# Which engine makes which batch's scale and shift rows in an AdaLN block

**Trace summary.** The page is one execution under the profiler, slowest core; times in us unless marked ns, Lnnn a source line. Parts: engine busy times, 40 slices in busy tenths (PEclk is TensorE's granted clock), DMA queues, the critical chain, the costliest instruction groups (busy, mean ns, idle before and its releaser), DMA issues.

```text
span 475.6 us, 7302 instructions
## 1 busy us (share of the span) xinstructions
PE 447.3 (94%) x2208; PEld 358.7 (75%) x2208; DVE 336.0 (71%) x681; ACT 140.9 (30%) x301; POOL 132.0 (28%) x161
## 2 busy tenths in 40 slices
PE   4999998599999988995999999999999999999997
PEld 1677777486888876764778888888888888888886
DVE  6778888986335454689787787787878777876553
ACT  1735554224333331353022122202220221222110
POOL 0134444531453464234412012201220120122111
PEclk9999999999999997998999999999999999999999
DMA  7999000000200000420010110011011101100001
GB/s 289 388 387 352 1 0 0 0 1 8 83 0 0 0 0 0 140 82 17 29 45 1 44 44 22 22 44 44 3 42 44 44 1 44 44 23 38 8 23 45
DMA packets 14575, 28.52 MB, mean 60 GB/s; under 512 B 1120, under 2 KB 1376, under 8 KB 14560
## 3 DMA queue, kind: packets, MB, share of 16 engines
q1 hardware_dynamic: 14560, 28.34, 16.7%
HBM read 24.14 MB, written 4.19 MB: 60 GB/s over the span
## 4 chain that ended last, share of the span: by engine, by line
PE 77%; DVE 11%; POOL 5%; issue 3%; ACT 2%; DMA 1%; SPq 0%; POOLq 0%; DVEq 0%; ACTq 0%
PE bank L991 28%; PE bank L1120 7%; PE bank L1121 6%; PE bank L1137 5%; PE bank L1152 5%; PE bank L1146 5%; PE bank L1147 5%; PE bank L976 3%; DVE h L691 3%; PE bank L1159 3%; PE bank L1042 2%; POOL var_eps L333 2%; PE bank L1074 1%; PE bank L1127 1%; PE bank L1099 1%
## 5 line engine op out<-in xcount | busy, mean ns | idle before, releaser
L333 POOL TENSOR_SCALAR var_eps<-mean_var 128x1 f32<-128x1 f32 x32 | 17.0, 532 | 216.4 <-DVE mean_var L682 216.1
L991 PE MATMUL bank<-w_hi,hT_hi 128*128 128x512 f32 x192 | 57.4, 422 | 0.0
L1120 PE MATMUL bank<-wa_hi,hT_hi 128*128 128x512 f32 x128 | 54.5, 426 | 0.1
L991 PE MATMUL bank<-w_hi,hT_lo 128*128 128x512 f32 x192 | 52.1, 394 | 0.8 <-DVE hT_lo L696 0.8
L991 PE MATMUL bank<-w_lo,hT_hi 128*128 128x512 f32 x192 | 52.6, 396 | 0.1
L1121 PE MATMUL bank<-wa_lo,hT_hi 128*128 128x512 f32 x128 | 50.4, 394 | 0.0
L696 DVE TENSOR_TENSOR hT_lo<-bank,hT_hi 128x512 fp32r<-128x512 f32 x32 | 22.1, 690 | 39.2 <-ACT hT_hi L457 39.1
L1146 PE MATMUL bank<-wb_hi,sT_hi 128*128 128x512 f32 x120 | 46.7, 389 | 0.0
L1147 PE MATMUL bank<-wb_lo,sT_hi 128*128 128x512 f32 x120 | 46.7, 389 | 0.0
L691 DVE SCALAR_TENSOR_TENSOR h<-h,rstd,mods 128x512 f32<-128x512 f32 x32 | 33.3, 1042 | 17.0 <-POOL rstd L335 15.3
L991 PEld LDWEIGHTS bank<-w_lo,hT_hi 128*128 128x128 f32 x192 | 36.8, 192 | 8.7 <-DVE w_lo L700 0.5
(11 more groups left out here) (128 smaller groups left out, 860.3 us busy)
## 6 DMA issues: line engine op xcount, KB each, us to landing
xq<-x SPq DMA_DIRECT2D x18, 256.0 KB, 2.6
wmod_raw<-wmod SPq DMA_DIRECT2D x4, 1024.0 KB, 14.8
out<-xq SPq DMA_DIRECT2D x15, 256.0 KB, 2.0
wmod_raw<-wmod SPq DMA_DIRECT2D x4, 512.0 KB, 5.5
wo_f<-wo SPq DMA_DIRECT2D x2, 1024.0 KB, 10.2
wa_raw<-wa SPq DMA_DIRECT2D x1, 2048.0 KB, 16.6
xq<-x SPq DMA_DIRECT2D x1, 2048.0 KB, 19.1
wb_raw<-wb SPq DMA_DIRECT2D x1, 2048.0 KB, 9.1
```

What stands on the lines that cost most here:

```text
L333: nc.gpsimd.tensor_scalar(var_eps[:], mean_var[:, 1:2], LN_EPS, None, ALU.add).then_inc(var_ready, 1)
L991: last = mm(dst, part[:, cols(k)], w_of(k), start=(part is hi and w_of is w_hi_of and k == 0), stop=(part is passes[2][0] and w_of is pass ...
L1120: mm(up_ps[j][:], hT_hi[:, cols(k)], wa_hi[:, k, cols(j, C)], start=(k == 0), stop=False)
```

**Old kernel.**

| | us |
|---|---|
| time, median of 3 (range) | 476.82 (476.0 to 477.36) |
| span of the profiled execution | 475.6 |
| TensorE busy | 447.3 (94%) |
| VectorE busy | 336.0 (71%) |
| ScalarE busy | 140.9 (30%) |
| GpSimd busy | 132.0 (28%) |
| 0 to 12 us: TensorE, VectorE busy | 5.86, 8.40 |
| 24 to 36 us: TensorE, VectorE busy | 11.36, 8.99 |
| 75 to 100 us: TensorE, VectorE busy | 18.87, 22.67 |

**Reference program.**

```python
mod = (silu(c) @ wmod).reshape(2, 6, 1, 512)          # c: 2 x 512, wmod: 512 x 3072
sa, ca, ga, sb, cb, gb = (mod[:, n] for n in range(6))
ga, gb = floored_gate(ga), floored_gate(gb)           # sign times max(|.|, 0.25)
h = layernorm(x) * (1 + ca) + sa                      # x: 2 x 1024 x 512
q, k = elu(h @ Wq.T) + 1, elu(h @ Wk.T) + 1           # 16 heads of 32
v = h @ Wv.T
x = x + ga * (linear_attention(q, k, v) @ Wo.T)
h = layernorm(x) * (1 + cb) + sb
return x + gb * top2_experts(h)                       # 8 experts of rank 128
```

**Modification.** Entry 0's two rows are now made by TensorE with four matmuls each, and VectorE sums entry 1's, after the query feature map of tile 0. TensorE adds those two sums over partitions between the key and the value matmuls of tile 1; ScalarE copies them to the rows ahead of its own tile 1. The loads of the two rows' weights are cut in four quarters each in place of two halves. The statistics of tile 1 move ahead of the low part of the value weights on VectorE.

```diff
-                for g in range(2):
-                    k = slice(g * KC // 2, (g + 1) * KC // 2)
-                    sp.dma_start(wmod_raw[:, n, k, :], chunked(wmod[:, cols(IN_WMOD[n], C)])[:, k, :]).then_inc(arrived[g], 16)
+                for k in range(KC):
+                    sp.dma_start(wmod_raw[:, n, k, :], chunked(wmod[:, cols(IN_WMOD[n], C)])[:, k, :]).then_inc(arrived[k], 16)
...
-            spread_mod(0, mod_ps[0], CA, 0)
-            spread_mod(1, mod_ps[1], SA, 0)
+            spread_mod(0, direct_ps[CA], CA, 0)
+            spread_mod(1, direct_ps[SA], SA, 0)
             split_w(K)
             split_hT(0)
             split_w(V)
-            spread_mod(2, direct_ps[CA], CA, 1)
-            spread_mod(3, direct_ps[SA], SA, 1)
             split_w(Q)
...
             tile(0)
+            spread_mod(2, mod_ps[0], CA, 1)
+            spread_mod(3, mod_ps[1], SA, 1)
             act.wait_ge(sb_in, 16)
             tile(1, d=B)
...
-                                    silu_c[:, :, 1].unsqueeze(2).broadcast_to((P, KC, P)), ALU.mult).then_inc(silu_wide_ready, 1)
+                                    silu_c[:, :, 0].unsqueeze(2).broadcast_to((P, KC, P)), ALU.mult).then_inc(silu_wide_ready, 1)
...
-            mod_sums(0, CA, [0], ca_in)
-            mod_sums(1, SA, [0], sa_in)
             dve.wait_ge(x_in[0], 16)
...
-            rest_of_w(V, 1)
             dve.wait_ge(x_in[1], 16)
             statistics(1, xq[:, 1, :])
+            rest_of_w(V, 1)
             rest_of_w(Q, 2)
...
             phi_q(0)
+            mod_sums(0, CA, [1], ca_in)
+            mod_sums(1, SA, [1], sa_in)
             dve.wait_ge(x_in[2], 16)
             dve.wait_ge(sb_in, 16)
             tile(1, 0, B, SB)
...
-            mod_direct(CA, range(KC // 2), ca_in)
-            sum_mod(0, 0)
-            mod_direct(CA, range(KC // 2, KC - 1), ca_in)
-            sum_mod(1, 1)
-            mod_direct(CA, range(KC - 1, KC), ca_in).then_inc(mod_mm, 1)
-            mod_direct(SA, range(KC // 2), sa_in)
+            for n, arrived in ((CA, ca_in), (SA, sa_in)):
+                mod_direct(n, range(KC), arrived).then_inc(mod_mm, 1)
             pe.wait_ge(ident_ready, 1)
             transpose_h(0)
-            mod_direct(SA, range(KC // 2, KC), sa_in).then_inc(mod_mm, 1)
...
-                    pe.wait_ge(mod_ready, 4)
+                    pe.wait_ge(mod_ready, B)
...
-            tile(1)
+            times_k(1)
+            for e in range(B):
+                sum_mod(e, e)
+            rest_of_tile(1)
```

More of the change, by code:

```diff
@@ L189, in adaln_block @@
         c_in, wo_in, router_in, wa_in, wb_in = (sem(s) for s in ("c_in", "wo_in", "router_in", "wa_in", "wb_in"))
-        ca_in, sa_in = ([sem(f"{row}_in{g}") for g in range(2)] for row in ("ca", "sa"))
+        ca_in, sa_in = ([sem(f"{row}_in{g}") for g in range(KC)] for row in ("ca", "sa"))
         sb_in, wmod_in = sem("sb_in"), sem("wmod_in")
@@ L650, in mod_sums @@
                         acc = mod_acc[b if arrived is None else d]
-                        if arrived is not None and k % (KC // 2) == 0:
-                            dve.wait_ge(arrived[k // (KC // 2)], 16)
+                        if arrived is not None:
+                            dve.wait_ge(arrived[k], 16)
                         if k == 0:
@@ L658, in mod_sums @@
                             else:
-                                dve.wait_ge(mod_step, before + len(entries) * (k - first) + b - len(entries) + 1)
+                                dve.wait_ge(mod_step, before + len(entries) * (k - first - 1) + entries.index(b) + 1)
                             last = nc.vector.scalar_tensor_tensor(out=acc[:], in0=wmod_raw[:, n, k, :],
@@ L967, in mod_direct @@
                 for k in chunks:
-                    if k % (KC // 2) == 0:
-                        pe.wait_ge(arrived[k // (KC // 2)], 16)
+                    pe.wait_ge(arrived[k], 16)
                     last = mm(direct_ps[n][:], silu_wide[:, k, :], wmod_raw[:, n, k, :], start=(k == 0), stop=(k == KC - 1))
```

**Forecast.** Bounds: the first batch's late rows in the head, TensorE from tile 1 on. 29.73 - 1.0 + 5.84 + 3.64 = 38.2 us against 33.93, about 4.3 later, plus 0.4, gave 481.5 us (479.3 to 483.3).

**After the run.** The edit cost 2.1% of the run time.

The kernel after takes 486.83 us (485.98 to 487.88, 5 runs) against 476.82 before, a ratio of 1.0211 with a 95% interval of 1.0193 to 1.023: 10.0 us slower. The forecast was 481.5, with a range to 483.3. The profiled execution took 487.88 us and has a span of 486.0, so it is the slowest of the five.

The account below looks back on a forecast made before the run.

Parts of the forecast that it names:

- h of tile 0 should come about 1 us earlier: In the head: taking VectorE's sums (2.92 us a row) out should end h of tile 0 about 1 us before 14.93.
- 1.0 us gained by tile 1: Head: estimated gain of 0.6 to 1.3 us, say 1.0, by the time tile 1 begins.
- whatever the rows do: Head: ScalarE splits the key weights from 13.19 to 15.09 us, claimed not to depend on the scale and shift rows.
- The sums' 5.84 us: VectorE after tile 0's query feature map, ahead of h of tile 2: second batch's sums cost two times 2.92 us.
- some 0.6 for the last sum and half of 5.49: TensorE in tile 1, after 34.6 us: last sum 0.6 and values half of 5.49, making 37.9.
- The 0.4 us for ScalarE's and VectorE's later work: ScalarE's feature maps wait behind two new spreads and VectorE's next sums start later against TensorE: put at 0.4 us.
- nothing that gives it back: After tile 1: everything hangs on this chain, so the delay of about 4.3 us should not be recovered later.
- forecast for 38.2: h of tile 2 ready at 29.73 - 1.0 + 5.84 + 3.64 = 38.2 us, where TensorE could take it at 33.93.

**Why the prediction was wrong.**

The forecast had the way right and half of the size: 481.5 us where 486.83 was measured, with 476.82 before.

**The main cause.** The second batch's eight VectorE sums stand right behind the query feature map of tile 0, and TensorE may not go on from the keys to the values of tile 1 until they are done. Its two waits there were 1.79 and 1.84 us. With the same sums added to the kernel before, and its head left as it was, the time rose by 6.3 us. With the sums moved into VectorE's idle time in the head, and all else of the change kept, the ratio to the kernel before fell from 1.0211 to 1.0076, some 6.4 us.

About half of the loss came back when TensorE was kept busy. With extra matmuls in the head and in the two waits, and the sums where the change puts them, the kernel took 482.50 us beside 487.76 for the changed kernel on the same chip: 5.3 us are put down to the slow pace of TensorE at the start of the head (matmuls 0.85 us apart instead of 0.43) and its lower clock behind waits, and the other 5.3 us, down to the 477.21 of the kernel before, are the waits', the sums' and the head's. In the slower of two profiles of the changed kernel TensorE was granted 0.50 of its full clock from 16.20 to 22.70 us, behind the wait for h of tile 0, and 0.55 in the mean from 37.40 to 43.90, behind those of tile 1; in the other it lost the clock in tile 1 alone, with 0.50 from 36.00 to 39.00 us and 0.80 from 39.00 to 40.00. The 6.4 and the 5.3 us overlap, as moving the sums takes away the waits and with them what the clock loses behind them.

**Point by point.**

- "h of tile 0 should come about 1 us earlier", and 1.0 us gained by tile 1: this step failed. Only the VectorE sums taken out of the head were priced, not the TensorE work that takes their place. The two rows are 16 matmul instructions, 0.85 us apart at first and 0.43 later, 9.54 us in all. h of tile 0 ended at 16.09 us instead of 14.93. In three more traces with these rows on TensorE and no matmuls added in the head it ended at 15.19 to 16.08, later than before in each. The keys of tile 1 started at 29.67 us in the slower profile of the changed kernel and at 27.95 to 28.85 in those three, against 28.19 before. Even with TensorE fed in the head and in tile 1 they started at 28.05, which gains 0.14 us. Before, VectorE and TensorE had shared the rows' work. Nor does ScalarE split the key weights at the same time "whatever the rows do": the split stands behind the copies of the two rows in ScalarE's program, and it began at 14.35 us instead of 13.19.
- The sums' 5.84 us: right. They ran from 31.33 to 37.36 us, 6.03. Where the sums alone were added to the kernel before, and no lower clock followed, the transposes of tile 2 started at 38.61 us, 4.8 us later than the 33.77 before, TensorE's own two additions included.
- The values behind the sums, "some 0.6 for the last sum and half of 5.49": this term was mis-sized. It had TensorE come back at full pace. From the start of the second sum to the transposes of tile 2 were 6.63 us (37.42 to 44.05). With TensorE fed, at the full clock, the same pieces took 1.11 + 2.77 = 3.88, so 0.5 us of the miss is the size of the two pieces and some 2.75 the lower clock.
- The 0.4 us for ScalarE's and VectorE's later work: not there. The transposes of tile 2 and those of tile 3 are both 10.12 us later than before.
- "nothing that gives it back": right, by the same two numbers and by the span, which is 10.4 us longer at the end.

The terms against the trace: the transposes of tile 2 were forecast for 38.2 and came at 44.05. Of these 5.85 us, the head has 2.7 (the query map of tile 0 ended at 31.42 us, forecast 28.7), the sums have about 0.1, and what lies behind them about 3.0. With TensorE fed at both places, the time of 482.50 lay within the forecast's range up to 483.3, so what broke the range was TensorE's pace: the head gained nothing, and the term behind the sums had no lower clock in it.

That TensorE's pace in the head depends on what it did before rests on the spacing of its matmuls alone: the changed kernel's first matmuls lie 0.85 us apart and the later ones 0.43, with the granted clock at 1.00 both from 4.20 to 9.00 and from 9.00 to 13.70 us. With TensorE fed from 1.11 us on, in the kernel with extra matmuls in the head alone, those from 5.35 to 7.50 us already lie 0.43 apart. Behind the waits it rests on the clock: with extra matmuls at both places it was 1.00 in the windows where the changed kernel had 0.50 and 0.55.

What stays open is behind which wait the clock falls. With the sums added to the kernel before, and with extra matmuls in the head alone, the profiled runs had waits of 1.4 to 1.8 us in tile 1 and a clock of 1.00 behind them; the two profiled runs of the changed kernel had 0.55 and 0.85 there. In tile 0 a wait of 2.5 us for h stands in four traces: in two of them the granted clock fell around it (0.50 in one profile of the changed kernel, 0.74 with matmuls added only in tile 1's waits), in the other two it stayed at 1.00.

**What to carry to other kernels.**

When work moves from one engine to another, price it on the engine that takes it, too, and look at what that engine did in the same stretch before. Price a wait that is put on the path by more than its length, and look at what follows it. The two waits of TensorE here were 1.79 and 1.84 us long, and in both profiles of the changed kernel the second sum took 2.07 and 2.08 us behind them, at a granted clock of 0.50, instead of 1.12. The slower pace, with the slow start of the head, is put at half of the loss (5.3 of 10.5 us). Sums that are needed eight tiles later should not stand between two pieces of the path; the idle time of VectorE in the head took the same eight operations for 6.4 us less.

**What was not expected of the hardware.**

A pair of waits of 1.6 to 1.8 us, with 1.1 us of work between them, was followed by a granted clock of 0.50 in both profiles of the changed kernel: the second sum took 2.07 and 2.08 us instead of 1.12. Behind waits of 1.69 and 1.84 us it was 1.00 in the profile of the kernel with extra matmuls in the head alone. The same program also differs from run to run: the changed kernel took 485.98 to 488.87 us in four runs, with a mean granted clock of 0.978 in the fastest and 0.972 in the slowest.
